# Token loads a block ahead, output loads on two queues, and another order of the attention's matmul groups

### What is the reference?

```
x: 2 x 2048 x 1024 float32; 32 query heads, 8 key/value heads, head size 32
xn = layernorm(x)
q, k, v = xn @ Wq.T, xn @ Wk.T, xn @ Wv.T          # q and k then rotated (RoPE)
scores = q . k / sqrt(32), causal mask
ctx = softmax(scores) @ v                          # four query heads share a key head
s = ctx @ Wo.T
g = silu(xn @ (qw * sw).T + bias)
out = x + s * g
```

### What was edited?

Phase A: the four loads of block 1 are issued in the preamble, and in the loop the load of block nb+2's tile k comes at the "turn" step of block nb, as soon as that tile of block nb+1 has been split; it was issued at the start of block nb, for block nb+1. Phase B: MAX_AHEAD goes from 118 to 83 with another TENSOR_ORDER of the same letters; loads of the group after next start at step 5 of the group's end, not 3; the store of contexts and the gather of sums at step 4, not 1; the inversion at step 9, not 7. Phase C: rows of x and of the gate are loaded through ScalarE's queue, right behind the output store of the same tile (the first four pairs ahead of everything); SyncE loads contexts and inverses only.

```diff
--- before.py
+++ after.py
@@ -347,20 +347,23 @@
             for t in range(TT):
                 load_x(0, t)
             load_tables(0, 0)
+            for t in range(TT):
+                sp.wait_ge(rest_done, t + 1)
+                load_x(1, t)
 
             def body(i, u, last):
                 nb = 2 * i + u
                 if not last:
-                    for t in range(TT):
-                        sp.wait_ge(rest_done, nb * TT + t + 1)
-                        sp.sem_inc(passed, 1)
-                        load_x(nb + 1, t)
-
                     sp.wait_ge(pair_done, nb * QK + 1)
                     sp.sem_inc(passed, 1)
                     load_tables(nb + 1, 1 - u)
                 for s in steps(last):
                     kind, k = s
+                    if kind == "turn" and not isinstance(i, int):
+
+                        sp.wait_ge(rest_done, (nb + 1) * TT + k + 1)
+                        sp.sem_inc(passed, 1)
+                        load_x(nb + 2, k)
                     if kind == "qk":
                         n = u * QK + k
                         slot = n % QS
@@ -634,7 +637,7 @@
 P_GEN = 8
 NKT = T // P
 SHIFT_STAGES = 2
-RELOAD_AT, INVERT_AT = 3, 7
+RELOAD_AT, INVERT_AT = 5, 9
 STEPS = [(qb, kt) for qb in range(NQB) for kt in range(TT * (qb + 1))]
 MAXIMA = [(qb, h, t, c) for qb in range(NQB) for c in range(qb + 1) for h in range(G) for t in range(TT)]
 UNITS = [(qb, kt, n) for qb in range(NQB)
@@ -659,13 +662,13 @@
 
 
 LOWEST = -3.3e38
-MAX_AHEAD = 118
+MAX_AHEAD = 83
 VALUES_BEHIND, SUMS_BEHIND = 0, 0
 TENSOR_ORDER = """
-SMSMMMSSSMSMSMMSVSMSSMSVSSMMSMSSVSSMSUSSMSMUSMSMSVUUMSMSMSMVMSMMSSMSUSMSMSMMSVSMMSMSMSVMSSSVSMSM
-SMSMSSVSMSMSMSUSMMSMSMSUSMMMSSVSSMVSSMMVSMUSMSMUUMSMSMMSMVSVSMSSMMSVSMSMSMSMSVSMSMMSSVSMSSVSMSMS
-MSVSSMSVSSMSMMSMSUMSMSMSMVSSMMSMVMSSMSMMUSMSMSUSMSSMMSUSMSMMSVSMUSMSSMMSMVMUMSMSSMVMSMMSSSMMSVMS
-MMVMSSMMSMSVMMSMVSMMSSMMSMVMSMSMMVMSMMVMMSSMSMVMSMSMVMSMVMMVMSMSMSVMMSMSVMMSMSVMSSUMMMVUUMUUUM
+SSMMMSMSMSMMSMSMSMVMSMSSUSMSSVSMSSMSVSMSVMSMSMSUSMMSUUMMSSMSMVMSMMSSMSVSMSSMMSMSVSSMMSMSUSMMSMSS
+VSSMMSMSSSUMSSMSMMSVSSMSMVSMSSMMSMUSSSMMMSVSMSMUSMSMSMVSUUMSMSSMMMVMMSSMMSVMSMSMSMMSVMSSMSMVSMSS
+VSSMMMSSVSSSVSSMSMSMMSUSMMSMSMSVMSMSMSVSMSSMUSUSSVSSMSUSMMMSSVMSUSMSSMVMUSMSSMMMVMSSMMVMMSSMSMVM
+MMSMVMMSSSMMVMMSMMMSVMSMSSVMMSSMSMVMSMSMSMSVMSMSMSMVMMSVMSMMSSSMSMVSMMVMMVSSMMVMSUMMMVMUUUUUMM
 """
 
 
@@ -701,7 +704,7 @@
                     put(period, "tile", k // G)
                     for s in norms:
                         s[0] += 1
-                        if s[0] == 1:
+                        if s[0] == 4:
                             put(s[1], "store", s[2])
                         if s[0] == INVERT_AT:
                             put(s[1], "invert", s[2])
@@ -1112,15 +1115,9 @@
 
             for g in range(HKV):
                 load_unit(0, g)
-            for nb in range(NBLK):
-                for t in range(TT):
-                    wait(sp, res_done, (nb - 1) * TT + t + 1)
-                    rows = slice(nb * TB + t * P, nb * TB + (t + 1) * P)
-                    sp.dma_start(xin[:, t, :], x[rows, :]).then_inc(xg_in[t], 16)
-                    sp.dma_start(gin[:, t, :], g_dram[rows, :]).then_inc(xg_in[t], 16)
-                    if nb + 1 < NBLK:
-                        for g in range(2 * t, 2 * t + 2):
-                            load_unit(nb + 1, g)
+            for nb in range(1, NBLK):
+                for g in range(HKV):
+                    load_unit(nb, g)
 
         @block.tensor
         def _(pe):
@@ -1183,12 +1180,21 @@
                 act.wait_ge(scaled, nb * HKV + g + 1)
                 nc.scalar.activation(cx[:, nb % 2, 0, g, :], craw[:, g, :], ACT.Copy).then_inc(high_done, 1)
 
+            def load_rows(nb, t):
+                rows = slice(nb * TB + t * P, nb * TB + (t + 1) * P)
+                act.dma_start(gin[:, t, :], g_dram[rows, :]).then_inc(xg_in[t], 16)
+                act.dma_start(xin[:, t, :], x[rows, :]).then_inc(xg_in[t], 16)
+
+            for t in range(TT):
+                load_rows(0, t)
             for g in range(HKV):
                 high_unit(0, g)
             for nb in range(NBLK):
                 for t in range(TT):
                     act.wait_ge(res_done, nb * TT + t + 1)
                     act.dma_start(out[nb * TB + t * P:nb * TB + (t + 1) * P, :], res[:, t, :]).then_inc(stored[t], 16)
+                    if nb + 1 < NBLK:
+                        load_rows(nb + 1, t)
                     if nb + 1 < NBLK:
                         for g in range(2 * t, 2 * t + 2):
                             high_unit(nb + 1, g)
```

### What did one profiled run look like?

The page is one execution under the profiler, slowest core; times in us unless marked ns, Lnnn a source line. Parts: engine busy times, 40 slices in busy tenths (PEclk is TensorE's granted clock), DMA queues, the critical chain, the costliest instruction groups (busy, mean ns, idle before and its releaser), DMA issues. The chain is left out here.

```text
span 3129.0 us, 84109 instructions
## 1 busy us (share of the span) xinstructions
PE 2888.5 (92%) x34400; PEld 1341.2 (43%) x34400; DVE 2269.3 (73%) x5449; ACT 1726.7 (55%) x3092; POOL 1312.0 (42%) x1211
## 2 busy tenths in 40 slices
PE   4499999899996999999999999999999999679999
PEld 3254445444541444444444444444444444234334
DVE  8576656766647888888988988888888888044443
ACT  3222222222210888988898889888988888611100
POOL 1011111101110666866786677667766866600000
PEclk7599999999995999999999999999999999889999
DMA  6212222222214145334534443444345333567764
GB/s 242 78 41 92 84 90 63 73 80 90 68 46 130 37 96 122 80 83 96 111 79 96 96 95 85 95 106 91 72 96 122 79 81 67 111 210 232 229 217 169
DMA packets 187397, 330.61 MB, mean 106 GB/s; under 512 B 71936, under 2 KB 116992, under 8 KB 174464
## 3 DMA queue, kind: packets, MB, share of 16 engines
q1 hardware_dynamic: 168576, 207.67, 22.0%
q0 software_dynamic: 13824, 100.67, 16.1%
q10 hardware_dynamic: 4608, 16.78, 1.4%
HBM read 143.13 MB, written 80.22 MB: 71 GB/s over the span
## 5 line engine op out<-in xcount | busy, mean ns | idle before, releaser
L925 ACT ACTIVATE prob<-p_sc,exp_scale 128x512 f32<-128x512 f32 (+3 forms) x2560 | 1391.4, 633 | 266.5 <-PE p_sc L1035 254.0
L961 DVE TENSOR_REDUCE mpart<-p_max 128x1 f32<-128x512 f32 x1536 | 957.8, 681 | 106.5 <-PE p_max L1022 101.8
L1022 PE MATMUL p_max<-ks,qs 96*32 96x512 f16 (+3 forms) x10240 | 856.5, 358 | 35.7 <-DMA qs<-q_pairs 20.5
L1035 PE MATMUL p_sc<-qs,ks 98*32 98x512 f16 (+3 forms) x10240 | 844.5, 349 | 9.2 <-ACT prob L925 7.1
L1050 PE MATMUL p_val<-prob,vs 128*32 128x512 f32 (+3 forms) x5120 | 584.3, 529 | 4.5 <-POOL prob L871 3.3
L964 DVE CUSTOM_DVE_ANT_0 p_max<-p_max,future 128x128 f32<-128x128 f32 (+3 forms) x1024 | 478.7, 514 | 94.8 <-PE p_max L1022 92.1
L892 POOL TENSOR_TENSOR total<-prob 128x512 f32<-128x512 f32 x384 | 479.1, 1281 | 131.2 <-ACT prob L925 127.9
L892 POOL TENSOR_TENSOR psum<-prob 128x512 f32<-128x512 f32 x384 | 493.0, 1424 | 40.7 <-DMA total<-psum 26.5
L1022 PEld LDWEIGHTS p_max<-ks,qs 96*32 96x32 f16 x10240 | 283.8, 96 | 495.7 <-DVE mpart L961 233.3
L1035 PEld LDWEIGHTS p_sc<-qs,ks 98*32 98x32 f16 x10240 | 284.3, 95 | 409.5 <-ACT prob L925 257.7
L585 PE MATMUL acc<-xt,w_qkv 128*128 128x512 f16 x1920 | 437.2, 385 | 1.2 <-ACT xt L515 1.2
(11 more groups left out here) (87 smaller groups left out, 1946.9 us busy)
## 6 DMA issues: line engine op xcount, KB each, us to landing
total<-psum POOLq DMA_DIRECT2D x96, 1024.0 KB, 7.6
qs<-q_pairs SPq DMA_DIRECT2D x192, 128.0 KB, 4.0
xin<-in_x SPq DMA_DIRECT2D x32, 512.0 KB, 5.7
q_pairs<-pair SPq DMA_DIRECT2D x64, 256.0 KB, 2.6
gate<-gout SPq DMA_DIRECT2D x64, 256.0 KB, 2.2
contexts<-craw SPq DMA_DIRECT2D x64, 256.0 KB, 2.2
inv_in<-sum_inverses SPq DMA_DIRECT2D x64, 256.0 KB
craw_in<-contexts SPq DMA_DIRECT2D x64, 256.0 KB
```

The costliest lines, as they stand in the source:

```text
L925: nc.scalar.activation(prob[:, step % P_GEN, h, o:TB], p_sc[n % S_BANKS][:, o:TB], ACT.Exp, scale=c["exp_scale"][:, 0:1]).then_inc(exp_don ...
L961: nc.vector.reduce_max(into, bank[:, 0:TB], AX.X).then_inc(max_taken, 1)
L1022: ins = nc.tensor.matmul(p_max[n % M_BANKS][w:w + DH, 0:width], qs[u][0:KD, qb, h, t * P + w:t * P + w + DH], ks[u][0:KD, cb * TB:cb * TB ...
L1035: ins = nc.tensor.matmul(p_sc[n % S_BANKS][w:w + DH, o:TB], ks[u][0:KS, kt * P + w:kt * P + w + DH], qs[u][0:KS, qb, h, o:TB], start=True, ...
```

### What were the times without the change?

| | before |
|---|---|
| median of three runs | 3132.78 us (3129.94 to 3132.94) |
| the profiled execution | 3130.74 us, span 3129.0 us |
| busy TensorE / VectorE / ScalarE / GpSimd | 2888.5 / 2269.3 / 1726.7 / 1312.0 us |
| mean granted TensorE clock | 0.952 |
| TensorE busy in 1500 to 1700 us (phase B) | 198.44 of 200 us, VectorE 175.94, ScalarE 168.90 |
| the 64 shift transposes of phase B | first at 966.6 us, last at 2651.3 us |
| first matmul of phase C | 2740.04 us |
| output phase, 2780 to 2850 us | DMA share 0.73, 232 GB/s |
| maxima of full tiles (L961) / exponentials (L925), mean | 681 ns / 633 ns |

### What was predicted before the run?

TensorE was taken as the limit wherever fed, so only its gaps and slow-clock stretches could be won. Projections -47, attention about -8 and output -20 us summed to -75 us: 3058 us, range 3022 to 3092.

### What happened to the run time?

Run time went up by 0.84%.

The changed kernel takes 3156.74 us (3156.17 to 3160.99) against 3131.36 us before: 1.0084 times the time, 95% interval 1.0066 to 1.0101, 25 us slower. 3058 us had been forecast. The profiled execution has a span of 3155.1 us against 3129.0 us.

The account below looks back on a forecast made before the run.

Parts of the forecast that it names:

- the size of the wait: Attention, fourth query block's shift: 20 letters or 5.5 us of lead; 1 us of wait in 16 groups, +16 us.
- Its way to slower: Shift wait of 5 us a group (+90 us) and output casts held up, only projections gaining: about 3150 us; slower 0.03.
- Projections: Before the transposes: token loads a block ahead remove all six TensorE gaps, 38.6 us plus slow clock behind: -47 us.
- Start of the attention: Before the scores' steady flow, VectorE full on maxima: 35 fewer ahead at 0.68 us each, 24 us shorter.
- End of the attention and steady groups: ScalarE-limited end: 35 scores move into a steady period of 105 us for 160, 23 us against 22: nothing.
- Output: Output phase, loads on two queues: seven blocks save 3.5 us each, the first loses 4: -20 us.

### Why was the prediction wrong?

**The main cause.** The change makes the kernel 25 us slower because each of 16 attention groups now waits 4.9 us for four small copies that carry the softmax shift of its fourth query block. They land beside a 1 MB accumulating transfer that GpSimd issues 0.3 us behind the first of them; in the kernel before, the DMA engines were 0.04 busy behind the same copies. When that one transfer was held until the copies had landed, with the order of the matmul groups, the lead and all work unchanged, the waits fell from 77.6 to 9.4 us and the kernel from 3156.7 to 3067.2 us. With the attention's order put back whole it took 3068.6 us.

**The step that failed: the size of the wait.** The prediction saw that only 20 letters of the order string (TENSOR_ORDER), 5.5 us, were left for the chain from the last maximum to the rows, and took 4.9 us up to the last issue plus a landing short enough (about 1.6 us) to leave a wait of 1 us a group, +16 us. The issue part was nearly right (5.2 us). The landing took 4.7 us; with the big transfer out of its way it was 1.1 us. The rows read for the prediction show only the issue of the copies, at a place where the DMA engines were 0.03 busy, and their landing was filled in as if the engines stayed free, though the page before shows 96 transfers of 1 MB with 7.6 us each to landing in the same phase. In the kernel before, the same copies had 93 letters of lead, and how long they took to land made no difference. The Trainium skill, "DMA: Bandwidth & Descriptors", section "Queues, rings and completion order", says that a DMA engine goes round robin between the queue rows it has work for, a packet at a time. The traces show that copies issued by SyncE are slowed by a transfer that GpSimd issues, 4.7 us against 1.1 us; they do not show packets, so whether this round robin makes the 4.7 us stays open.

**What a wait costs on top.** 16 waits of 4.9 us are 77.6 us, but from the first to the last exponential 107.2 us were lost. Behind a wait the granted clock falls (0.72, 0.50 and 0.92 in three stretches of 2 us, 0.50 being the 1.2 GHz level), which is 1.7 us in the group read and, as an estimate, 27 us in 16. The prediction had put a price on this behind the gaps of the projections and none behind the waits of the attention. The Trainium skill, "TensorE: Matmul & The Clock Gate", section "Part 1: The HAM clock gate", tells of the two levels, 1.2 and 2.4 GHz, and of the lower one after idle time. The trace agrees: TensorE was idle for 4.8 us, and the granted clock was 0.50 from 1352 to 1354 us.

**Its way to slower was partly right.** The prediction named a shift wait of 5 us in each group as the strongest way to slower, priced at +90 us, and gave the slower side 0.03. The wait came at 4.9 us. It needed no second failure of the output loads to make the kernel slower, since 107.2 us were lost and not 90; with them failing too, it said 3150 us. That sum holds only if the 24 us of the shorter start are kept (3132.8 - 47 - 24 + 90 = 3152 us); with the projections alone gaining, as it says, it is 3176 us.

**Projections: right.** Six gaps of TensorE gone, with the loads a block ahead, were put at -47 us; the stretch up to the first row copy is 52.6 us shorter, and TensorE is busy for 10.00 of 10 us where a gap had been. (The clock of 0.59 that the prediction took for the stretch behind a gap was read within the gap, where TensorE was busy 0.40 of 5 us; in the 5 us behind it was 0.73.)

**Start of the attention: nearly right.** 35 fewer maxima ahead were put at -24 us; it is -19.9 us.

**End of the attention and steady groups: not quite nothing.** Apart from the wait they were put at nothing, with a period of 105 us; the period before is 106.2 us. With the one transfer held, the new order has a period of 107.1 us and still takes 1709.4 us from the first to the last exponential against 1695.4 us for the old one, 14 us more, which gives back most of the start. That is why the new order without the wait (3067.2 us) and the old one (3068.6 us) come out the same.

**Output: right in kind, wrong in its first block.** Of the eight blocks seven were put at -3.5 us each and came to -2.8 (322.1 to 302.3 us). The first was put at +4 us and cost 11.1 us. In that start 4 MB of gate and token rows go out on ScalarE's queue beside the contexts, and the timeline shows the context loads stuck at issue:

```profile
2766.16 7.49 SPq L1114 DMA_DIRECT2D craw_in<-contexts  x1
2773.69 1.78 SPq L1113 DMA_DIRECT2D inv_in<-sum_inverses  x1
2775.51 6.98 SPq L1114 DMA_DIRECT2D craw_in<-contexts  x1
```

Before, the issue of a context load took up to 3.7 us ahead of the first output matmul. So the two queues bring 8.7 us (19.8 - 11.1) and not 20. This is read from the two traces; that the gate and token rows are the cause was not isolated by a run.

**Left open.** The same order with 95 maxima ahead has no wait for rows and still takes 3128.7 us. Its windows show VectorE nearly full where ScalarE is not, and TensorE waits 24.3 us in all, in 48 waits, for VectorE's shift computation, but no run separated that balance. Nor did a run say where the last 10 us between the held transfer (3067.2 us) and the transfers cut to 8 elements (3057.5 us) go.

### What carries over to other kernels?

When a change shortens the lead of a small DMA on the critical path, price its landing with what else is in the DMA engines at its new place, whoever issues it, and not only its issue; here 1.1 us became 4.7 us. Where the two collide, moving the big, patient transfer a few microseconds (its issuer was idle) can be worth as much as putting back the order of the whole stage, here 89.5 against 88.1 us. A lead parameter that also slides one stream of work against another is not a clean test of the lead: hold the order fixed and move the competitor.

### What did the hardware show that was not expected?

- Transfers of 6 MB a group (DMA share 0.41 to 0.43 in the attention) cost nothing outside the spread of the runs where no engine waits for a small copy (3066.1 us with each cut to 8 elements a partition, 3068.6 us in full). Where TensorE waits for one, the same cut took off 99 us (3156.7 to 3057.5 us), and delaying a single one of the six by 4 us took off 89.5 us with all their bytes kept.
- Four copies of 2 KB took 4.7 us to land behind their last issue beside a 1 MB transfer of another engine, and 1.1 us when that transfer was issued just as early but held only 8 elements a partition.
- A wait of 4.7 us was enough to bring the granted clock to 0.50 for 2 us after TensorE had gone on, and the whole group to 0.98; with waits of 0.6 us it stayed at 1.00.
